# Attention in pairs of units: turns by row halves into the unit's own score banks, products riding between score halves, and the values of both units together

### Which function is being tuned?

```python
xn = (input - mu) * rsqrt(var + EPS) * gamma + beta          # over a whole sample
q = einsum('oc,ncs->nos', Wq, xn) + bq                       # 8 heads of 64 channels
k, v = split(einsum('od,nds->nos', Wkv, context) + bkv)      # 8 heads of 64 channels each
att = softmax(einsum('nhqc,nhkc->nhqk', q * scale, k * scale), axis=-1)
y = einsum('nhqk,nhkc->nhqc', att, v)
out = einsum('co,nos->ncs', Wo, y) + bo
x = input + out
x = rwkv(x, ...)
```

### What was edited?

Loops run over pairs of units, a = 0, 2, ..., 14 and b = a + 1. What it does:

- **Banks.** Each unit has two banks of its own, from three sets taken in turn. `score(g)` fills them, and `turn(g)` writes the transposed probabilities back over them, once all four exponentials of the unit are done. A score waits for the two copies `take_pT` of the unit three before it, in place of exponentials.
- **Turns.** A unit's 8 transposes of 128 rows become 16 of 64 rows, each with 64 moving columns in place of 128: one of the upper 64 query rows into the first bank and one of the lower 64 into the second, alternating. `pT` gets a layout in which ACT copies one bank, and DVE the other, in runs of 64 columns; each copy is 128x512 as before. `turned_ready` is raised once a unit, not once a head.
- **TensorE's order.** `turn(a)`, `score(a+2)`, `turn(b)`, `score(b+2)`, `attend(a)`, `attend(b)`.
- **Products ride.** Each of the 14 products after `qq` 0 and 1 (`RIDES`; `z` is now 8 products of 256 columns) is two matmuls that stand between those of a score: one opposite to the score's first matmul and one opposite to its last. Both write the same bank, so the second waits for the end of the first (`ride_side`). A product is taken whole, 128x512, by one engine: ACT for even units, ahead of the exponentials of the same unit, DVE for odd ones, after the row maxima.
- **The start.** Product `qq` 1 no longer waits for the copies of `qq` 0; `score(1)` follows `score(0)` at once, and the foldings come after both.
- **DVE's order in a pair.** `take_pT(a)`, `invert_sums(b, 1)`, the residual of a finished sample, `row_max(a+2)` twice, `take_pT(b)`, `invert_sums(a+2, 0)`, `row_max(b+2, 0)`, `invert_sums(a+2, 1)`, `row_max(b+2, 1)`, a ride, `invert_sums(b+2, 0)`. ACT: `take_pT(a)`, a ride, four exponentials, `take_pT(b)`, four exponentials.
- **The first half of `norm1`** is normalised and transposed in pair 12 ahead of its `attend`, and ACT's affine of it follows the last exponentials.

```diff
-    pT = sb("pT", [P, 2, 2, QT, C])
-    score_banks = banks[0:3]
-    turned = banks[3:5]
+    pT = sb("pT", [P, 2, 2 * QT * QT, 2, CC])
+    unit_banks = [(banks[0], banks[1]), (banks[2], banks[3]), (banks[4], banks[6])]
...
+    RIDES = {0: ("qq", 2), 1: ("qq", 3), 2: ("z", 0), 3: ("z", 1), 4: ("z", 2), 5: ("z", 3), 6: ("qq", 4), 7: ("qq", 5),
+             8: ("qq", 6), 9: ("z", 4), 10: ("qq", 7), 11: ("z", 5), 12: ("z", 6), 13: ("z", 7)}
...  (DVE)
+        for a in range(0, UNITS, 2):
+            b = a + 1
+            m, v = divmod(a, HP)
+            take_pT(a)
+            invert_sums(b, 1)
+            if m > 0 and v == 0:
+                dve.wait_ge(out_bias_ready, 1)
                 add_residual(m - 1)
+            if a + 2 < UNITS:
+                row_max(a + 2, 0)
+                row_max(a + 2, 1)
...
+            take_pT(b)
+            if a + 2 < UNITS:
+                invert_sums(a + 2, 0)
+                row_max(b + 2, 0)
+                invert_sums(a + 2, 1)
+                row_max(b + 2, 1)
+                if b + 2 in RIDES:
+                    take_ride(b + 2)
+                invert_sums(b + 2, 0)
...  (ACT)
+            take_pT(a)
+            if a + 2 in RIDES:
+                take_ride(a + 2)
+            if a + 2 < UNITS:
+                exps(a + 2, 0)
+                exps(a + 2, 1)
+            take_pT(b)
+            if a + 2 < UNITS:
+                exps(b + 2, 0)
+                exps(b + 2, 1)
...  (TensorE, score)
+            if g > 2:
+                pe.wait_ge(pT_by_act, g - 2)
+                pe.wait_ge(pT_by_dve, g - 2)
...
+            part(0, 0)
+            if g in RIDES:
+                wait_ride(g)
+                ride_half(g, 1).then_inc(ride_side, 1)
+                part(0, 1)
+                part(1, 0)
+
+                pe.wait_ge(ride_side, g + 1)
+                ride_half(g, 0).then_inc(ride_full, 1)
+                part(1, 1)
...
+        def turn(g):
+
+            pe.wait_ge(probs_ready, 4 * g + 4)
+            for h in range(2):
+                pe.wait_ge(norm_ready, 4 * g + 2 * h + 2)
+                for k in range(QT):
+                    for q in range(QT):
+                        n = (h * QT + k) * QT + q
+                        for half in range(2):
+                            ins = nc.tensor.transpose(turned(g, half)[:, n, :],
+                                                      probs[HALF[half], g % 2, h, q, k * P:(k + 1) * P],
+                                                      ident[HALF[half], HALF[half]])
             ins.then_inc(turned_ready, 1)
...
+        product_qq(0)
+        product_qq(1)
         score(0)
-        product("qq", 2)
+        score(1)
...
+        for a in range(0, UNITS, 2):
+            b = a + 1
+            for g in (a, b):
+                turn(g)
+                if g + 2 < UNITS:
+                    score(g + 2)
+            if a == UNITS - HP:
+                pe.wait_ge(ride_taken, len(RIDES))
+                norm1.turn(nc, pe, norm_banks, ident, [0])
+            attend(a)
+            attend(b)
```

More of the change, by code:

```diff
@@ L624, in tensor, with product_qq @@
         shared.keep_clock(nc, misc[1], 6)
-        def product(kind, n):
-            at = MISC.index((kind, n))
-            if at > 0:
-                kind_was, n_was = MISC[at - 1]
-                pe.wait_ge(qq_by_act if kind_was == "qq" else z_by_act, n_was + 1)
-                pe.wait_ge(qq_by_dve if kind_was == "qq" else z_by_dve, n_was + 1)
+        def product_qq(n):
+            p, v = divmod(n, HP)
+            pe.wait_ge(xn_ready, p + 1)
+            if n == 0:
+                pe.wait_ge(wqk_by_act, 1)
+                pe.wait_ge(wqk_by_dve, 1)
+            for s, bank in enumerate(misc if n == 0 else unit_banks[2]):
+                ins = nc.tensor.matmul(bank[:, 0:C], wqk[HALF[s], v, :, :], xn[HALF[s], p, :], start=True, stop=True)
+            ins.then_inc(qq_full, 1)
@@ new lines, in wait_ride, with ride_half @@
+        def wait_ride(ride):
+            kind, n = RIDES[ride]
+            if ride == 0:
+                pe.wait_ge(qq_by_act, 1)
+            elif ride == 1:
+                pe.wait_ge(qq_by_dve, 1)
+            else:
+                pe.wait_ge(ride_taken, ride)
+            if kind == "qq":
+                pe.wait_ge(xn_ready, n // HP + 1)
+            elif n == 0:
+                pe.wait_ge(wz_by_act, 1)
+                pe.wait_ge(wz_by_dve, 1)
+        def ride_half(ride, side):
+            kind, n = RIDES[ride]
@@ L633, in product @@
             if kind == "qq":
                 p, v = divmod(n, HP)
[L635 to L652 removed]
+                weights, moving = wqk[HALF[side], v, :, :], xn[HALF[side], p, :]
+            else:
+                m, j = divmod(n, 2)
+                weights = cd[HALF[side], m, side * P:(side + 1) * P]
+                moving = wz[HALF[side], 2 * j:2 * j + 2, :, :]
@@ L654, in score @@
+            return nc.tensor.matmul(ride_bank(ride)[:, side, :], weights, moving, start=True, stop=True)
         def score(g):
@@ L676, in turn @@
-        def turn(g, h):
-            pe.wait_ge(norm_ready, 4 * g + 2 * h + 2)
-            if g > 0:
-                pe.wait_ge(pT_by_dve if h else pT_by_act, g)
-            for k in range(QT):
-                for q in range(QT):
-                    ins = nc.tensor.transpose(turned[h][:, k * C + q * P:k * C + q * P + P],
-                                              probs[:, g % 2, h, q, k * P:(k + 1) * P], ident[:, :])
+            if g == 2:
+                pe.wait_ge(wz_by_act, 1)
+                pe.wait_ge(wz_by_dve, 1)
+                pe.wait_ge(out_bias_ready, 1)
@@ new lines, in score, with part @@
+            if g > 2:
+                pe.wait_ge(pT_by_act, g - 2)
+                pe.wait_ge(pT_by_dve, g - 2)
+            def part(h, q):
+                ins = nc.tensor.matmul(scores(g, h)[:, q * C:(q + 1) * C], qq[HALF[h], m, v, q * P:(q + 1) * P],
+                                       cd[HALF[h], m, :], start=True, stop=True)
+                if q == QT - 1:
+                    ins.then_inc(scores_ready, 1)
+            part(0, 0)
[7 more added lines that the diff above has]
+                part(1, 1)
+            else:
+                part(1, 0)
+                part(0, 1)
+                part(1, 1)
```

222 lines of the change are left out of this document (85 added, 137 removed).

### What does the profiler show before the change?

The page is one execution under the profiler, slowest core; times in us unless marked ns, Lnnn a source line. Parts: engine busy times, 40 slices in busy tenths (PEclk is TensorE's granted clock), DMA queues, the critical chain, the costliest instruction groups (busy, mean ns, idle before and its releaser), DMA issues.

```text
span 130.3 us, 2359 instructions; the slowest of 8 cores (125.7 to 130.3 us)
## 1 busy us (share of the span) xinstructions
PE 116.3 (89%) x780; PEld 77.3 (59%) x780; DVE 87.4 (67%) x222; ACT 66.1 (51%) x210; POOL 49.2 (38%) x103
## 2 busy tenths in 40 slices
PE   6899788599999999979997999899998899887790
PEld 2373555357667565656665664676677779653690
DVE  0224375767676877777866665596779999828853
ACT  3010277748777866975976815202444215323740
POOL 0000025345544544765954810024267987100000
PEclk9999999999999999999999999999999999999999
DMA  2960999900000000000000000000000000000002
GB/s 67 221 156 4 334 294 299 409 21 5 5 0 0 0 0 5 3 0 0 5 3 0 0 0 5 0 0 0 0 3 0 0 5 0 0 0 0 0 0 81
DMA packets 1979, 6.27 MB, mean 48 GB/s; under 512 B 432, under 2 KB 1584, under 8 KB 1840
## 3 DMA queue, kind: packets, MB, share of 16 engines
q1 hardware_dynamic: 1680, 5.79, 14.5%
q10 hardware_dynamic: 288, 0.33, 1.3%
HBM read 5.86 MB, written 0.26 MB: 47 GB/s over the span
## 4 chain that ended last, share of the span: by engine, by line
PE 69%; DVE 16%; issue 6%; ACT 4%; DMA 3%; DVEq 0%; ACTq 0%
PE bank L670 13%; PE bank L683 13%; PE bank L702 13%; PE bank L142 4%; PE bank L1187 4%; PE bank L640 3%; DMA X<-x_dram 3%; PE bank L1272 3%; DVE s L997 3%; PE bank L240 2%; DVE xj L926 2%; PE bank L650 2%; DVE a L986 2%; ACT probs L553 2%; PE bank L1348 2%
## 5 line engine op out<-in xcount | busy, mean ns | idle before, releaser
L377 POOL TENSOR_SCALAR probs<-probs,recip 128x256 f32<-128x256 f32 x64 | 29.8, 478 | 32.6 <-DVE recip L452 32.6
L553 ACT ACTIVATE probs<-bank,neg_max 128x256 f32<-128x256 f32 x64 | 30.0, 479 | 14.1 <-PE bank L683 7.3
L446 DVE TENSOR_REDUCE neg_max<-bank 128x2 f32<-128x512 f32 x32 | 21.7, 683 | 13.4 <-PE bank L670 13.3
L670 PE MATMUL bank<-cd,qq 64*128 64x256 f32 x128 | 18.1, 400 | 1.1 <-ACT qq L561 0.6
L702 PE MATMUL bank<-pT,z 128*64 128x256 f32 x128 | 17.2, 391 | 1.9 <-issue 1.9
L683 PEld LDWEIGHTS bank<-ident,probs 128*128 128x128 f32 x128 | 13.7, 141 | 6.7 <-POOL probs L377 5.4
L683 PE MATMUL bank<-ident,probs 128*128 128x128 f32 x128 | 17.5, 280 | 0.0
L670 PEld LDWEIGHTS bank<-cd,qq 64*128 64x128 f32 x128 | 11.3, 186 | 7.3 <-issue 5.8
L142 PE MATMUL bank<-idle 128*128 128x512 bf16 x36 | 12.8, 504 | 1.2 <-DVE idle L407 1.2
L896 POOL TENSOR_TENSOR rs<-r,s 128x256 f32<-128x256 f32 x15 | 11.5, 773 | 5.7 <-ACT r L1110 2.7
L470 DVE COPY pT<-bank 128x512 f32<-128x512 f32 x16 | 11.0, 686 | 3.6 <-PE bank L683 3.3
(11 more groups left out here) (137 smaller groups left out, 165.5 us busy)
## 6 DMA issues: line engine op xcount, KB each, us to landing
params_sb<-params_dram SPq DMA_DIRECT2D x1, 4272.0 KB, 16.9
cd<-ctx_dram SPq DMA_DIRECT2D x2, 256.0 KB, 7.4
params_sb<-params_dram SPq DMA_DIRECT2D x1, 322.5 KB, 7.6
params_sb<-params_dram ACTq DMA_DIRECT2D x1, 260.0 KB, 5.7
X<-x_dram SPq DMA_DIRECT2D x1, 256.0 KB, 4.2
out_dram<-X SPq DMA_DIRECT2D x2, 128.0 KB, 1.7
params_sb<-params_dram ACTq DMA_DIRECT2D x1, 65.0 KB, 3.8
state_sb<-state_dram SPq DMA_DIRECT2D x1, 32.0 KB, 3.2
```

What stands on the lines that cost most here:

```text
L377: nc.gpsimd.tensor_scalar(row, row, recip[:, s, n:n + 1], 1.0, ALU.mult, ALU.mult)\
L446: nc.vector.tensor_reduce(neg_max[:, s, 2 * h:2 * h + 2], shape3(scores(g, h)), mybir.AxisListType.X, ALU.max, negate=True).then_inc(max_r ...
L553: nc.scalar.activation(probs[:, s, h, q, :], scores(g, h)[:, q * C:(q + 1) * C], ACT.Exp, bias=neg_max[:, s, n:n + 1], accum_out=sums[:, s ...
L670: ins = nc.tensor.matmul(scores(g, h)[:, q * C:(q + 1) * C], qq[HALF[h], m, v, q * P:(q + 1) * P], cd[HALF[h], m, :], start=True, stop=True)
```

### What were the times without the change?

| | us |
|---|---|
| median of 3 runs | 130.31 (130.15 to 130.44) |
| span of the profiled execution (core 1, the slowest) | 130.3 |
| first score of the attention to its last value product | 15.1 to 77.8 |
| TensorE busy over the span | 116.3 (89%) |
| VectorE, ScalarE, GpSimd busy | 87.4, 66.1, 49.2 |

### What was predicted before the run?

TensorE was taken to bound the steady part, a chain through DVE, ACT and POOL the start. Start, pairs and stalls summed to an attention ending at 69.2 us instead of 77.8: 130.3 - 8.6 = 121.7 us, range 120.2 to 126.4.

### What happened to the run time?

The kernel now needs 4.9% less time.

The changed kernel takes **124.76 us** (median of 4 runs, 123.15 to 124.81) against 130.38 (4 runs), a ratio of 0.951 with an interval of 0.938 to 0.963. The forecast was 121.7 and its range 120.2 to 126.4: the time lies inside, but 3 us above the forecast. Most of this chapter is about these 3 us, as the mechanism itself came out close to its numbers. Times here are medians of all executions, while a ratio and its interval leave out executions in a slow state (one die at a lower clock, or over 1.5% above the kernel's fastest), so that the two can differ a little.

What follows compares the result with a forecast made beforehand.

Steps and rivals of the forecast that it cites:

- What bounds the kernel, and the turn: Steady part bound by TensorE, start by DVE, ACT and POOL; a unit's turn takes 0.53 us instead of 1.02.
- A step: In a turn, two transposes, one on each row half; eight make a turn, each forecast at 0.06 us.
- The second case: In turns, weight loads bound each pair of transposes at 0.11 us in place of 0.06: 126.1 us, chance 0.20.
- The slower case: In turns, the two row halves don't run side by side, 0.22 us per pair of transposes: 135.6 us, chance 0.07.
- The chain: Per pair, turn(a), DVE copy, inversion, POOL, turn(b)'s second half: TensorE stalls 0.65 us; 6.20 us with two rides.
- The others keep up: ACT's pT(b) copy hidden by 0.2 us, POOL by 0.3; a residual costs 0.3 in pairs 4, 8 and 12.
- its last paragraph: Signs in the changed profile; wrong if turns aren't shorter or a value stage waits for ACT, not POOL.
- the lower bound: For pT copies in runs of 64 columns: today's 0.69 us kept; the upper bound adds 0.25 a pair.
- third case: A ride's second half needs some 0.3 us more after its first; seven odd scores lose it: 123.8 us, chance 0.15.
- The start: First units: score 0 at 14.6 us, turn(0)'s second half at 19.85, turn(1) continues at 22.5, pair 2 at 26.0.
- The 8.6 us: Gain over the whole attention: it was to end at 69.2 us, where it ended at 77.8.
- the last term of the sum: At the kernel's end: 130.3 - 8.6 = 121.7 us, taken for both profile and median, as the two agreed.

Runs made afterwards that it cites:

- the repeat: The changed kernel run again with no edit: 123.73 us (122.81 to 125.16), ratio 0.944 to the kernel before.

### Why was the prediction right, and where it was off?

**What bounds the kernel, and the turn.** Right. A step was forecast at 0.06 us: transposes of one half start 0.06 apart (four in 0.40, the last one 0.22). The 16 of a unit hold the next stage back by 0.55 us (0.53 forecast). The second case, with steps of 0.11, fell. By the Trainium skill ("TensorE: Matmul & The Clock Gate", section "LDWEIGHTS (loading the stationary operand)") a load's time goes by its columns and not by its rows, 107 ns for 128 columns. The traces agree in part: a single load of a turn is about as long with 64 rows as with 128, though 138 and 141 ns and not 107. But the distance from one to the next is 0.06 with 64 rows and 0.11 with 128, so what I drew from the page, that halving the rows gains nothing, did not hold. Rows and moving columns were halved together, and no run says which of them did it. In the earlier trace rows the first two loads of 128 rows were already 0.06 apart, which speaks against the rows.

**The row halves.** The slower case wanted steps of 0.22 us. The upper halves alone take what both take, so it fell too.

**The chain.** The second half of turn(b) was forecast at 2.71 us after the pair's start: 2.60 (24.63 - 22.03). Each link holds within 0.1: copy at 0.75 (0.78), inversion 0.61 later (0.61), POOL 0.25 later (0.26), 0.93 long (0.93), TensorE 0.06 after it (0.13). The stall is 0.46 and not 0.65, since TensorE arrives 0.08 later and POOL's product is there 0.11 earlier. The pair: 6.20 forecast, 6.22 measured, which is in part luck: what comes ahead of the second half of turn(b) is 0.11 shorter than forecast, and what comes behind it 0.12 longer (3.62 and not 3.50).

**The others keep up.** Right in the pairs without a residual. Of those with one, pairs 4 and 8 take 6.58 and 6.72 us, 0.36 and 0.50 more than the others where 0.3 was forecast, and pair 12 takes 6.58 (6.44 to 6.52 forecast). In them `attend(b)` does wait for ACT's copy of pT(b), as the forecast had it for them (in the chain of core 0 the copy is at 33.28 and the value products at 33.81), though its last paragraph names such a wait as a sign of being wrong. The copies' short runs cost nothing on DVE (688 ns) and 15 ns on ACT, close to the lower bound. The handover of a ride (third case) didn't show in the changed kernel; it does once the wait for POOL is gone.

**The start.** Relative to ACT's first copy, the forecast had turn(0)'s second half at 5.84, turn(1)'s at 8.49 and turn(2) at 11.99; core 0 shows 5.70, 8.25 and 11.87. The attention was to take 69.2 - 14.01 = 55.19 us: 55.44.

**What follows** takes 52.5 us, as before, on cores with the clock kept. The 8.6 us are right for a core with neither gap nor lowering: 126.8 (median of the cores of the kernel before with the clock kept) less 8.6 is 118.2; core 0 has 118.1. With the gap, cores that kept their clock have a median of 119.0 in the repeat; without it, 118.5 in the run with the later load.

**The step that failed** is the last term of the sum, "in the profile and, as the two agree, in the median". They didn't agree. That span and median were both 130.3 was a coincidence. The shown execution's slowest core was one whose start was 3.5 us late (ACT's first copy at 14.01, on core 0 at 10.53), and by the 1.8 us that every other run has its time would be 132.1 us. The median of 130.3 belongs to a slowest span of 128.6, which is an undisturbed core's 126.8 and one lowering of the clock. I put a core against a median, and by luck the two errors cancelled: 118.2 + 1.8 + 1.7 for one lowering would again be 121.7. What was missing is that the changed kernel is disturbed **more**: its median belongs to a slowest span of 123.0, 4.8 above an undisturbed core where the kernel before has 1.8 (in the repeat 3.8). What the traces show of the difference:
- a gap of up to 1.6 us in the first value stage, which goes when the parameters' load comes later. The prediction says "no DMA is moved"; true, but the work was moved against the DMA, and a stage that came at 25 us on core 0, when little was left of the load, now comes at 20, while it runs. The instructions' packet was as late in the kernel before (19.0 us on core 0), but that was 6 us ahead of this stage.
- a second lowering of the clock, 1.3 us in the attention or 1.6 behind it. The kernel before shows two or more in 4 of 88 core runs, all in one execution of 144 us, the changed one in 8 of 48. The prediction forecast TensorE's waits, but priced them as waiting alone. Inside the attention every trace of the changed kernel and its versions has the lowerings at 15 to 24 us or at 62 to 70, by the waits of the first turns and of turn(15), and none between them, where each pair has its stall. That the waits bring them on is supported (fewer where they are filled or shorter, more with half the transposes), not proven, and those in the second layer have no explanation here.

The parts were measured, and on the slowest core of the profiled execution they make up the whole 3.3 us. Whether they do in the executions that set the median, whose slowest cores had mean clocks of 0.958 to 0.984, no trace says. A late start (12.2 to 12.5 us for ACT's first copy, with a lowering ahead of it) is a third part, found on slowest cores of the kernel before and of some later runs.

### What carries over to other kernels?

Before a sum is set against a median, look at all cores: take the undisturbed one as the base of the sum, and ask what the slowest adds to it, and whether the change alters that. A step that comes free on the critical engine shows the next wait at once (POOL, then the shared bank of the rides), so price an edit by the wait behind the one that it removes. When work is moved forward, lay the long DMA loads beside its new place.

### What did the hardware show that I had not expected?

- Two transposes on the two row halves take the time of one (13.0 us busy for all, 12.8 for one half alone), even when the program lists four of one half ahead of four of the other: TensorE ran them beside each other (eight in 0.46 us).
- A transpose of 64 rows with 64 moving columns repeats every 0.06 us on its row half, one of 128 rows with 128 moving columns every 0.11, while a single weight load lasts 138 ns in the one and 141 in the other.
- While a load of 4.27 MB ran (290 to 393 GB/s on core 5), TensorE paused up to 1.6 us with its inputs ready, on five cores of eight and at one place of the program; with the load moved, on none. The pause came where a packet of instructions arrived less than 1.9 us ahead of that place, and not where it came earlier.
- The granted clock fell to its lower level (0.53 and 0.62 in two windows of 2 us) on some cores and not on others at the same work and the same waits, each time at a cost of 1.3 to 1.6 us; with the waits filled it was kept through the attention on all sixteen cores of two profiled executions. Of the other executions no trace says where it fell.
